# One order of work for another: the head, the turned maxima, the last scores, two dense tiles and bf16 bias rows

### Which function is being tuned?

```python
def reference(x, ctx_768, g_xattn, g_ffn, ...):      # x 8x112x256, ctx 8x375x192, float32
    q = (layernorm(x) @ Wq + bq)                     # 16 heads of 16
    k, v = ctx_768 @ Wk + bk, ctx_768 @ Wv + bv
    attn = softmax(q k^T / 4)                        # for each tile and head, 112 x 375
    x = x + tanh(g_xattn) * ((attn @ v) @ Wo + bo)
    xt = layernorm(x).reshape(896, 256)
    probs = softmax(xt @ wg)                         # 8 experts
    idx = argmax(probs)                              # one expert for each token
    locations = cumsum(one_hot(idx)) - one_hot(idx)  # place within the expert
    gate = probs[idx] * (location < 112)             # 112 places for each expert
    return x + tanh(g_ffn) * gate * (xt @ W[idx]^T + b[idx])
```

### What does the change do?

The tables of steps are new, with a table of its own for the first and the last two rounds. In the head, the keys of tile 0 are projected and laid in two halves (even heads, then odd), by way of DVE instead of GpSimd; several loads go from ScalarE's queue to SyncE's; tile 1's keys are projected before its xn is turned. In the last round the maxima are split and turned in two halves, and tile 7's first six units of transposed scores are done in it. Tiles 0 to 5 are scattered; tiles 6 and 7 both go through all experts. The query bias (from tile 2 on) and the expert biases are three bf16 rows each, added by a product with ones or with a selecting matrix.

```diff
+HEADS = ((0, 1), (2, 3), (4, 5), (6, 7), (), (8, 9), (10,), (11, 12), (), (13, 14, 15), (), ())
+FIRST_HEADS = ((0,), (1, 2, 3), (4,), (5, 6), (7, 8), (9,), (10,), (11, 12), (13, 14), (15,), (), ())
+LATE_HEADS = ((0, 1, 2), (3,), (4, 5), (6, 7), (8, 9), (), (10, 11, 12), (13, 14), (15,), (), (), ())
+K_AT, Q_AT, V_AT = ((4, 5), (0, 1)), ((4, 6), (2, 3)), ((9, 10, 11), (7, 9, 10))
+PV_AT, WO_AT, X2T_AT, LOGITS_AT, MAX_AT = (0, 6), 5, 1, 3, 11
...
+TWO_UNITS = tuple((2 * n, 2 * n + 1) if n < HALF else () for n in range(UNITS))
+FIRST_OF_LAST = ((), (), (), (), (), (), (), (0,), (1,), (2, 3), (4,), (5,))
-ROUTED = ((0, 5), (5, 7), (7, 8))
-SENT = B - 1
+ROUTED = ((0, 6), (6, 7), (7, 8))
+SENT = B - 2
...
+            sp.dma_start(wk_sb[:, :, 0:128], wk_v[:, :, 0:128]).then_inc(s_wk, 16)
             load_ctx(0)
+            sp.dma_start(wk_sb[:, :, 128:D], wk_v[:, :, 128:D]).then_inc(s_wk2, 16)
...
-            lay(0)
+            def lay_first_keys(m, laid):
+                for part, ready in enumerate((s_hi, s_mid, s_lo0)):
+                    sp.wait_ge(ready, 1 + 2 * m)
+                    for j in range(NPROD):
+                        if K_PART[j] == part:
+                            sp.dma_start(k6[j:128:APART, 0, m:H:2, :], parts_k[:, 0, part, m, :])\
+                              .then_inc(laid, 16)
+            lay_first_keys(0, s_laid[0])
...
+            lay_first_keys(1, s_odd)
...
                 for c in range(2):
                     pe.matmul(at, wq_sb[:, c, cols], xnT[:, b, c, :], start=(c == 0), stop=False)
-                mm = pe.matmul(at, bq_sb[:, cols], ones_row[:, :], start=False, stop=True)
+                if b < 2:
+                    mm = pe.matmul(at, bq_sb[0:1, cols], ones_row, start=False, stop=True)
+                else:
+                    mm = pe.matmul(at, bq_rows[:, cols], ones_b[:, :], start=False, stop=True)
...
             project_k(0, 0)
-            project_k(0, 1)
+            pe.wait_ge(s_ident, 1)
+            turn_xn(0)
...
             project_q(0, 0)
             project_q(0, 1)
+            pe.wait_ge(s_wk2, 16)
+            project_k(0, 1)
             pe.wait_ge(s_wv, 16)
             for n in range(NCH):
                 project_v(0, n)
-            turn_xn(1)
...
             project_k(1, 0)
             project_k(1, 1)
-            pe.wait_ge(s_xnTe, 2)
-            project_q(1, 0)
-            project_q(1, 1)
-            for n in (2, 3, 4):
-                turn_xn(n)
             pe.wait_ge(s_ve, 2)
...
+                    if n == PV_AT[0] and 2 <= t < LAST:
+                        half_of_probs_v(t - 2, 1)
+                    if 1 <= t < 6 and n == PV_AT[1]:
+                        half_of_probs_v(t - 1, 0)
+                    if t >= 1:
+                        for u in units_in(t, n):
+                            scores_T(t - 1, u)
+                    if t == LAST:
+                        for u in FIRST_OF_LAST[n]:
+                            scores_T(LAST, u)
...
+                    if t < LAST and n == MAX_AT:
+                        turn_max(t)
+                    if t >= 6:
+                        for part in range(2):
+                            if n == LATE_PV_AT[part]:
+                                half_of_probs_v(t - 1, part)
+                        if n == LATE_WO_AT:
...
+                            through_wo(t - 1)
...
+                pe.matmul(at, pick[:, e, :], be_rows[:, :], start=False, stop=True).then_inc(s_y, 1)
+            def dense(tile, n):
...
                 for c in range(2):
-                    mm = pe.matmul(dense_banks[n][0:NQ, :], x2T[:, B - 1, c, :],
-                                   wT_sb[:, 2 * n:2 * n + 2, c, :], start=(c == 0), stop=(c == 1))
+                    pe.matmul(bank[0:NQ, :], x2T[:, B - 2 + tile, c, :],
+                              wT_sb[:, 2 * n:2 * n + 2, c, :], start=(c == 0), stop=False,
+                              skip_group_check=True)
+                for e in range(2):
+                    mm = pe.matmul(bank[0:NQ, e * D:(e + 1) * D], pick[:, 2 * n + e, :], be_rows[:, :],
+                                   start=False, stop=True, skip_group_check=True)
                 mm.then_inc(s_dense, 1)
...
-            pe.wait_ge(s_slot, 2)
-            through_wo(B - 1)
+            turn_xn2(LAST - 1)
+            scores_T(LAST, HALF)
+            half_of_probs_v(LAST, 0)
+            logits(LAST - 1)
+            scores_T(LAST, HALF + 1)
+            dense(0, 0)
+            scores_T(LAST, HALF + 2)
+            scores_T(LAST, HALF + 3)
+            dense(0, 1)
+            places(1)
+            scores_T(LAST, HALF + 4)
+            scores_T(LAST, HALF + 5)
+            dense(0, 2)
+            half_of_probs_v(LAST, 1)
+            dense(0, 3)
             turn_expert(0)
             turn_expert(1)
             product(0)
+            pe.wait_ge(s_mix, 1)
+            through_wo(LAST)
...
             turn_expert(7)
+            dense(1, 0)
+            places(2)
             product(6)
+            dense(1, 1)
             product(7)
-            for n in range(4):
-                dense(n)
+            dense(1, 2)
+            dense(1, 3)
...
+            def leave_max_rows(b):
...
+                nc.vector.tensor_copy(mrows[:, :], turned_max).then_inc(s_mrows, 1)
+            def lo_of_first(m):
+                dve.wait_ge(s_mid, 1 + 2 * m)
+                nc.vector.tensor_tensor(parts_k[:, 0, 2, m, :], rest_k[:, m, :], parts_k[:, 0, 1, m, :],
+                                        ALU.subtract).then_inc(s_lo0, 1)
...
-            def add_bias(e):
...
+            def combine(tile, e):
...
+                so_far = rows[:, b, X1:X1 + D] if e == 0 else last[tile][:, :]
+                nc.vector.scalar_tensor_tensor(
+                    last[tile][:, :], bank[0:NQ, e % 2 * D:(e % 2 + 1) * D], mix[:, tile, e:e + 1],
+                    so_far, ALU.mult, ALU.add).then_inc(s_read, 1)
```

More of the change, by code:

```diff
@@ L148, in build @@
         s_wk = sem("wk_loaded")
+        s_wk2 = sem("wk_for_odd_heads_loaded")
         s_wq = sem("wq_loaded")
@@ L318, in _ @@
                     lay(t + 2)
+                if t == 1:
+                    for r in range(3):
+                        sp.dma_start(be_sb[r * E:(r + 1) * E, :], be).then_inc(s_be, 16)
                 if 1 <= t <= 4:
@@ L340, in _ @@
                   .then_inc(s_xinx[e], 16)
-            sp.wait_ge(s_last, 1)
-            sp.dma_start(out[B - 1, :, :], last[:, :]).then_inc(s_lastout, 16)
-            sp.wait_ge(s_lastout, 16)
+            for n in range(2):
+                sp.wait_ge(s_read, E * (n + 1))
+                sp.dma_start(out[B - 2 + n, :, :], last[n][:, :]).then_inc(s_lastout, 16)
+            sp.wait_ge(s_lastout, 32)
         @block.tensor
@@ L482, in _ @@
                 project_v(0, n)
-            turn_xn(1)
-            pe.wait_ge(s_cones, 1)
+            pe.wait_ge(s_cones, 2)
             project_k(1, 0)
             project_k(1, 1)
-            pe.wait_ge(s_xnTe, 2)
-            project_q(1, 0)
-            project_q(1, 1)
-            for n in (2, 3, 4):
-                turn_xn(n)
             pe.wait_ge(s_ve, 2)
-            for t in range(B + 1):
-                front, attend = t < B, t >= 1
-                ahead = t + 2 < B
+            for t in range(B):
                 if t == 1:
@@ new lines, in _ @@
+                    if t == 0 and n == 1:
+                        pe.wait_ge(s_xnTe, 2)
+                        project_q(1, 0)
+                        project_q(1, 1)
+                    if t + 2 < B:
+                        for m in range(2):
+                            if n == at(K_AT, t)[m]:
+                                project_k(t + 2, m)
+                        if n == at(Q_AT, t)[0]:
+                            if t == 0:
+                                pe.wait_ge(s_bq, 1)
+                                turn_xn(2)
+                                turn_xn(3)
+                            if t == 1:
+                                turn_xn(4)
+                                pe.wait_ge(s_xnTe, len(XN_TURNS) - 1)
+                            if t == 5:
+                                pe.wait_ge(s_xnTe, len(XN_TURNS))
+                        for m in range(2):
+                            if n == at(Q_AT, t)[m]:
+                                project_q(t + 2, m)
@@ L518, in _ @@
+                    if 2 <= t < LAST and n == WO_AT:
+                        through_wo(t - 2)
+                    if t + 1 < B:
+                        if n == at(V_AT, t)[0]:
+                            pe.wait_ge(s_rest, min(2 * t + 7, 2 * B + 1))
                             pe.wait_ge(s_ve, 2 * t + 2)
-                        project_v(t + 1, n - 7)
+                        for c in range(NCH):
+                            if n == at(V_AT, t)[c]:
+                                project_v(t + 1, c)
@@ L533, in _ @@
[L533 to L556, removed]
@@ new lines, in _ @@
```

(132 more changed lines are left out.)

481 lines of the change are left out of this document (295 added, 186 removed).

### What did one profiled run look like?

One profiled execution on the slowest core, in us unless ns is written; L12 is line 12 of the kernel. 1 busy time (PEld: TensorE's weight loads), 2 busy tenths in 40 slices (PEclk: granted clock), 3 DMA queues, 4 the chain that ended last, 5 costly groups with the idle time before them and its releaser, 6 DMA issues.

```text
span 237.6 us, 4443 instructions
## 1 busy us (share of the span) xinstructions
PE 182.1 (77%) x1727; PEld 135.0 (57%) x1727; DVE 129.5 (55%) x315; ACT 83.4 (35%) x179; POOL 71.1 (30%) x80
## 2 busy tenths in 40 slices
PE   0953976669879898998988989679467787366894
PEld 0642644447757685775776768468345676245641
DVE  6124368625656846673764684764465434506653
ACT  0440143114543662544355366326202456022100
POOL 7174267800550510330060042030006501403540
PEclk9996898879999999999999999999758779959799
DMA  6697066730017606704640840589400600274110
GB/s 194 182 197 177 0 156 174 178 98 0 3 25 184 186 3 152 213 30 103 153 140 17 196 132 1 136 246 311 129 0 12 185 23 19 65 199 139 49 53 19
DMA packets 25526, 26.60 MB, mean 112 GB/s; under 512 B 9520, under 2 KB 23723, under 8 KB 25394
## 3 DMA queue, kind: packets, MB, share of 16 engines
q1 hardware_dynamic: 23360, 23.29, 37.3%
q0 software_dynamic: 944, 2.28, 3.1%
q10 hardware_dynamic: 1202, 0.76, 1.4%
HBM read 9.26 MB, written 5.29 MB: 61 GB/s over the span
## 4 chain that ended last, share of the span: by engine, by line
PE 53%; DVE 17%; DMA 10%; ACT 6%; issue 6%; POOL 4%; SPq 2%; ACTq 0%; another core or an unknown queue 0%; DVEq 0%; POOLq 0%
PE pj L365 10%; PE pj L382 8%; PE sc L395 8%; PE sT L411 8%; DMA q<-mrows 7%; DVE nmax L788 5%; PE misc L440 3%; PE pj L575 3%; DVE rest_k L778 3%; PE pj L374 3%; PE pj L375 2%; ACT parts_k L627 2%; PE sT L581 1%; SPq L337 1%; PE pv L426 1%
## 5 line engine op out<-in xcount | busy, mean ns | idle before, releaser
L788 DVE TENSOR_REDUCE nmax<-sc 112x1 f32<-112x375 f32 x128 | 66.5, 542 | 52.5 <-PE sc L395 52.0
L667 ACT ACTIVATE prob<-sT 125x448 f32<-125x448 f32 x96 | 51.7, 543 | 82.8 <-PE sT L411 79.4
L395 PE MATMUL sc<-k,q 126*112 126x375 bf16 x128 | 42.5, 357 | 13.7 <-DVE nmax L788 12.5
L411 PEld LDWEIGHTS sT<-q,k 128*125 128x125 bf16 x384 | 35.7, 146 | 19.6 <-DMA q<-mrows 10.2
L411 PE MATMUL sT<-q,k 128*125 128x112 bf16 x384 | 39.0, 232 | 8.5 <-DMA q<-mrows 7.3
L977 POOL TENSOR_SCALAR ve<-mv 112x1 f32<-112x1 f32 (+2 forms) x11 | 2.6, 234 | 99.8 <-DVE mv L821 96.3
L395 PEld LDWEIGHTS sc<-k,q 126*112 126x112 bf16 x128 | 15.9, 134 | 24.8 <-DVE nmax L788 20.0
L365 PE MATMUL pj<-ctx_sb,wk_sb 128*128 128x375 f32 x64 | 27.1, 557 | 0.0
L426 PE MATMUL pv<-prob,v_sb 125*32 125x112 f32 x768 | 23.3, 270 | 0.0
L986 POOL TENSOR_TENSOR parts_k<-rest_k,parts_k 128x750 bf16<-128x750 f32 x8 | 12.5, 1562 | 35.0 <-ACT parts_k L627 35.0
L382 PE MATMUL pj<-wv_sb,ctx_sb 128*125 128x256 f32 x84 | 22.8, 395 | 0.0
(11 more groups left out here) (117 smaller groups left out, 216.0 us busy)
## 6 DMA issues: line engine op xcount, KB each, us to landing
k<-parts_k SPq DMA_DIRECT2D x48, 187.5 KB, 3.2
q<-parts_q SPq DMA_DIRECT2D x48, 56.0 KB, 2.7
ctx_sb<-in_ctxT SPq DMA_DIRECT2D x8, 281.2 KB, 4.0
wT_sb<-in_wT SPq DMA_DIRECT2D x8, 256.0 KB, 3.0
slots<-xin SPq DMA_DIRECT2D x1, 1799.0 KB, 8.4
xin<-slots SPq DMA_DIRECT2D x8, 112.9 KB, 2.2
be_sb<-in_be SPq DMA_DIRECT2D x1, 896.0 KB, 13.1
xin<-slots SPq DMA_DIRECT2D x8, 112.0 KB, 3.0
```

The source lines that it names most:

```text
L395: pe.matmul(sc[h % 2][0:NQ, 0:NK], q6[0:MAXROW, b % RING, h, :], k6[0:MAXROW, b % RING, h, :], start=True, stop=True).then_inc(s_sc, 1)
L411: mm = pe.matmul(st[n % 2][0:CK, j * NQ:(j + 1) * NQ], k6[:, b % RING, h, c * CK:(c + 1) * CK], q6[:, b % RING, h, :], start=True, stop=True)
L667: nc.scalar.activation(prob[0:CK, n, :], st[n % 2][0:CK, 0:4 * NQ], ACT.Exp, scale=SCALE).then_inc(s_p, 1)
L788: nc.vector.tensor_reduce(nmax[:, h:h + 1], sc[h % 2][0:NQ, 0:NK], axis=AX.X, op=ALU.max, negate=True).then_inc(s_max, 1)
```

### How fast was the old version?

| what | before |
|---|---|
| median of 3 runs | 236.82 us (236.16 to 237.24) |
| profiled execution, its own time | 239.49 us |
| its span | 237.6 us |
| busy PE, DVE, ACT, POOL | 182.1, 129.5, 83.4, 71.1 us |
| PE waited for the maxima of the scores | 12.5 us in 18 waits |
| PE waited for the laid row of maxima, before `scores_T` | 7.3 us in 8 waits |
| PE waited for the parts of the maxima, before `turn_max` | 4.7 us in 7 waits |

### Faster or slower?

Change in run time: -9.7%.

The changed kernel takes 213.69 us (median of 4 runs, 213.22 to 215.69) against 237.03 us of the kernel before: a ratio of 0.9033, 95% interval 0.8966 to 0.9101. The profiled execution's span is 212.4 us; before it was 237.6 us.

The account below looks back on a forecast made before the run. The prediction took PE's work and order, broken by waits, as the bound. From 236.8 us it took 10 (head), 8.5 (middle rounds), 2.5 (round 7) and 4 (after it): 211.8, say 212 us, range 205 to 221.

Parts of the forecast that it names:

- What bounds the rounds: Middle rounds: PE's work and order decide the time; PE busy 17.84 of 19.85 us, VectorE 12.38, ScalarE 9.43.
- Middle rounds: Six rounds: cheaper query bias, later-turned maxima and moved probs times v give 18.4 us a round, 8.5 us gained.
- The query bias: Middle rounds: one bf16 product replaces a 0.40 us float32 pair, twice a round, saving 0.6 us.
- The head: Before the first scores: they start at 19 us, not about 30; round 0 takes some moved work; 10 us gained.
- Round 7 and the end: Round 7 gains 2.5 us; after it 45.4 us becomes 40, without the expert-row wait: 5 gained, less 1 for stalls.
- Tile 6's dense pass: End: tile 6 through all experts costs some 7.5 us, from 3.60 us for two of four parts.
- The way to slower: Every round: second dense pass and fixed DVE order stall PE, giving back head and round gains: 239 us; slower, chance 0.02.

### Why the forecast held, and which of its steps did not

The change took 23.3 us off (237.03 to 213.69 us), and the largest part is the new order of work in the middle rounds: in the profiled executions rounds 1 to 6 went from 117.3 to 102.7 us, 14.6 of 25.2 us, and 11.3 of these in rounds 3 to 5. There TensorE (PE) is busy for 16.06 of 16.06 us; before it was 17.84 of 19.85. With an order near the old one put back in rounds 1 to 5 and all else as changed, a round took 20.21 us and the kernel 238.62 us (236.07 to 241.46), as much as before the change. That run says a little too much, as its round is longer than the old one and its end ran at a lower clock. The end gave 9.9 us and the head 0.7.

- **What bounds the rounds.** The forecast read PE's work and its order as the bound, not VectorE (12.4 us busy) or ScalarE (9.4). That held in the full rounds of the changed kernel: with the float32 bias product put back, twice a round, a round grew by 0.98 us.
- **Middle rounds, 8.5 us forecast, 14.6 measured.** The direction was right; the size and the named cause were not. The step that failed said that turning the maxima later and moving probs times v would cover most of 2 us of idle PE. With just those two put back in the changed kernel a round stayed at 16.11 us. What makes the round short is the places of the projections and of the heads. With the projections of keys, queries and values alone in their old units (and ScalarE's steps with them) a round took 19.10 us and the kernel 229.59 us; with the old table of heads alone 17.33 and 219.74 us. The old order projects the queries in units 3 and 4. With it put back, VectorE waited for ScalarE to take their first part, then computed the rests, then the next maximum, and PE, with two banks for scores, waited up to 2.37 us. In the kernel before the same waits were there but shorter: 0.8 us of VectorE, 1.0 us of PE for maxima and 0.7 us for the laid row of maxima in one round. The new order projects keys in units 0 and 1 and queries in 2 and 3. The sum was also too small by its own words: 0.6 us of bias and most of 2.0 us idle are over 1.6 us, and it counted 1.4. Measured were 3.8 us in a full round, 0.98 of bias and 2.8 of stalls. That is more than the 2.0 us idle, as PE's busy time in a stalled round overstates its work: the same products counted 16.76 us busy in the round of 20.21 us and 16.06 in the round without stalls.
- **The query bias, 0.6 us a round forecast.** It measured 0.98 us.
- **The head, 10 us forecast, 0.7 measured.** This step failed. The first scores were forecast at 19 us and came at 21.94, 7.9 us earlier than before (29.84); in another execution of the same head they came at 18.16, as PE's products in front of them ran faster, so the mechanism of this half was right. But round 0 grew from 17.26 to 24.48 us, so that its maxima were turned at 46.42 in place of 47.10. PE's busy time in round 0 went from 12.15 to 17.70 us, with tile 1's queries and turned xn now in it, and VectorE's from 12.34 to 21.47, with the normalising of tiles 3 to 7 (4.47 us), which had come before the first scores, and a conversion of the maxima held for 3.47 us. PE waited 5.7 us for maxima, and then had three value projections (4.44 us, at a granted clock of 0.62) left between the last scores and the turn. The forecast had round 0 take over "some" of the work and booked about 1 us for it, where it cost 7.2. Cutting GpSimd's long instructions in eight brought the maxima's parts to 44.4 us, yet PE turned them at 48.01, since the value projections now took 5.33 us at a granted clock of 0.50; an earlier load of the fourth context as well left the turn at 47.68.
- **Round 7 and the end, 6.5 us forecast, 9.9 measured.** The wait for the expert rows (3.63 us) went, as forecast. PE's waits in this stretch fell from 18.7 to 9.4 us by the sums of its list of waits, with as much busy time (51.07 and 50.28 us), at a mean granted clock of 0.97 in place of 0.81. No run separates order and clock here, but the clock's part can be large: the same end took 63.3 us at 0.97, 66.0 at 0.92 and 68.5 at 0.87 in kernels that differ only ahead of it. Drawn on to 0.81, these give some 71.6 us, an estimate, against 73.2 before. The forecast read a low clock in round 7 (0.66) but had no term for it.
- **Tile 6's dense pass, 7.5 us forecast.** It costs 9.7 us: without it the kernel took 203.97 us. The products of its four parts take some 1.8 us each, and with the bias rows and VectorE's additions PE waited 1.68 and 1.06 us. The end was shortened in spite of this pass.
- **The way to slower** (the second dense pass and the fixed order of VectorE's work stall PE in every round) did not come: no wait of PE is left in rounds 3 to 5.

The total of 212 us came close by luck, since one term was 9.3 us too large and two were 6.1 and 3.4 us too small. A total that holds does not show that its terms do.

### What carries over to other kernels?

Where PE and VectorE hand scores back and forth through two banks, look at what VectorE has queued between two maxima and what that itself waits for, and feed its long steps early: keys and queries projected one unit later, with ScalarE's steps on them, cost 3.0 us of a 16.06 us round. (The fast order also has a maximum between VectorE's longer steps; that was not tried alone.) Before counting an earlier start as gained, add up the busy time of each engine in the stretch that takes over the work. When PE idles, its busy time overstates its work, so the floor of a round is lower than the busy row says. Before a difference of whole times is put down to an edit, compare the granted clock of the stretches that the edit does not touch.

### What did the runs show of the hardware that was not expected?

VectorE's conversion of 112x16 numbers took 3.47 us while GpSimd added over 112x2048 (41.61 to 46.12 us), and 3.14 us while GpSimd cleared 112x4112 (62.75 to 66.27); it ended as they ended. With GpSimd's instructions in eight pieces it took 0.17 us both times, and the turn of round 1 came 3.7 us earlier. One normalising step, which reads two tensors in SBUF, took 2.75 us beside GpSimd's two subtractions of 1.59 and 0.60 us, against 0.48 elsewhere. The Trainium skill, SBUF — State Buffer, section "Who interferes with whom", says that VectorE in a 2-port mode and GpSimd share a port pair which the first to issue holds for its whole instruction, and that a VectorE instruction with two SBUF inputs contends with a GpSimd one that reads SBUF. The traces agree: 3.47 us against 0.17, and 2.75 against 0.48.

A float32 product of one row (1x128 weights, 1x112) starts 0.40 us before the next product, and the bf16 product of 128 rows that replaces it 0.05 us. In a full PE queue the float32 one cost more than this difference: a round with two of them was 0.98 us longer, 0.49 us for each (17.04 against 16.06 us).
